# State-space phase: rectifier and three sums over positions on ScalarE, rows of B sent from the tile that is split

### What is the reference?

```python
h = _norm(x, (1, 2)) @ w_in.T + b_in           # mean and variance over positions and features
h0 = h
hc = conv1d(h, conv_w) + conv_b                # three taps along the positions
hc = silu(_norm(hc, (2,)))                     # mean and variance over positions, per feature
Bm = hc @ w_B.T + b_B;  Cm = hc @ w_C.T + b_C  # 16 states
Delta = softplus((hc @ w_d1.T + b_d1) @ w_d2.T + b_d2)
A_bar = exp(-Delta[..., None] * A)
BX = (Delta * hc)[..., None] * Bm[:, :, None, :]
states = associative_scan(A_bar, BX)           # s = A_bar * s + BX along the positions
y = einsum('blfn,bln->blf', states, Cm) + D * hc
out = _norm(y * silu(h0), (2,)) @ w_out.T + b_out + x
x = _layernorm(x + out)
```

### What was edited?

The rectifier of delta moves from VectorE (a tensor_scalar) to ScalarE (an activation). The sums over positions of the squares in both norms and of the convolution's output, which were reductions on VectorE, become accumulated outputs of ScalarE's activations; these sum over the whole free dimension, so each of the three activations is cut in four, one for each sequence. The separate tile `brow` for the rows of B goes, with the activation that wrote it: the store reads the first 16 partitions of `bcf`. GpSimd writes the remainder of the split to a new tile `rest` instead of into `bcf`.

```diff
--- before.py
+++ after.py
@@ -116,7 +116,7 @@
         drive_u = sb("drive_u", [128, 2, N])
         bcf = sb("bcf", [96, N])
         bc3 = sb("bc3", [96, 2, N], BF16)
-        brow = sb("brow", [STATES, 2, N])
+        rest = sb("rest", [96, N])
         bcopy = sb("bcopy", [128, 4, N])
         bx = sb("bx", [128, 4, N])
         state = sb("state", [128, 2, N])
@@ -140,8 +140,8 @@
         zero = tr("zero", "hpad")
         dzero = tr("dzero", "decay0 decay1")
 
-        vf = tr("vf", "sum sub ssum csum csub cssum clip relu")
-        sf = tr("sf", "sq lnv rstd h conv csq clnv crstd e1 ln1 sg1 e2 ln2 sg2 row bc hi absz ez lz mid")
+        vf = tr("vf", "sum sub csub clip")
+        sf = tr("sf", "sq lnv rstd h conv csq clnv crstd e1 ln1 sg1 e2 ln2 sg2 bc hi absz ez lz relu mid")
         pef = tr("pef", "mean var h conv bc z")
         gf = tr("gf", "cz silu gate r1 lo delta u")
 
@@ -200,8 +200,8 @@
                                 sp.wait_ge(load, 16)
                             sp.dma_start(xf[:, p, :], xres[:, ahead]).then_inc(load, 16)
                         if front and k == 12:
-                            sp.wait_ge(*sf.at("row", g + 1))
-                            sp.dma_start(S["rows"][q], brow[:, q, :]).then_inc(stored_b, 16)
+                            sp.wait_ge(*sf.at("bc", g + 1))
+                            sp.dma_start(S["rows"][q], bcf[0:STATES, :]).then_inc(stored_b, 16)
                         if main and k == 12:
                             here = at_columns(sp, g * N, N)
                             if begun(g - 1):
@@ -236,12 +236,11 @@
                         gp.tensor_tensor(b4(gate[:, q, :]), h0, b4(sig[:]), ALU.mult).then_inc(*gf.step("gate"))
                     if k == 14:
                         pool.wait_ge(*sf.at("hi", g))
-                        gp.tensor_tensor(bcf[:], bcf[:], bc3[:, q, :], ALU.subtract).then_inc(*gf.step("r1"))
+                        gp.tensor_tensor(rest[:], bcf[:], bc3[:, q, :], ALU.subtract).then_inc(*gf.step("r1"))
                     if k == 15:
                         pool.wait_ge(*sf.at("mid", g))
-                        gp.tensor_tensor(bc3[0:32, q, :], bcf[0:32, :], bc3[0:32, q, :],
+                        gp.tensor_tensor(bc3[0:32, q, :], rest[0:32, :], bc3[0:32, q, :],
                                          ALU.subtract).then_inc(*gf.step("lo"))
-                        pool.wait_ge(*vf.at("relu", g))
                         gp.tensor_tensor(delta[:, q, :], f2[:], f3[:], ALU.add).then_inc(*gf.step("delta"))
                     if k == 16:
                         pool.wait_ge(*gf.at("delta", g))
@@ -301,11 +300,11 @@
                     if k == 0:
                         pe.wait_ge(*vf.at("sum", g))
                         if begun(g - 1):
-                            pe.wait_ge(*vf.at("relu", g - 1))
+                            pe.wait_ge(*sf.at("relu", g - 1))
                         mm(pf[:, 0:NB], S["mean_all"][:], small[:, 0, :], start=True, stop=True
                            ).then_inc(*pef.step("mean"))
                     if k == 3:
-                        pe.wait_ge(*vf.at("ssum", g))
+                        pe.wait_ge(*sf.at("sq", g))
                         mm(pf[:, 0:NB], S["mean_all"][:], small[:, 1, :], start=True, stop=True
                            ).then_inc(*pef.step("var"))
                     if k == 5:
@@ -360,7 +359,9 @@
                         act.wait_ge(*vf.at("sub", g))
                         if begun(g - 1):
                             act.wait_ge(*gf.at("delta", g - 1))
-                        A(f2[:], f1[:], ACT.Square).then_inc(*sf.step("sq"))
+                        for b in range(NB):
+                            op = A(b4(f2[:])[:, b, :], b4(f1[:])[:, b, :], ACT.Square, accum_out=small[:, 1, b:b + 1])
+                        op.then_inc(*sf.step("sq"))
                     if k == 3:
                         act.wait_ge(*pef.at("var", g))
                         A(small[:, 2, :], pf[:, 0:NB], ACT.Ln, bias=S["eps"]).then_inc(*sf.step("lnv"))
@@ -376,12 +377,17 @@
                         op.then_inc(*sf.step("h"))
                     if k == 7:
                         act.wait_ge(*pef.at("conv", g))
-                        A(conv[:], pf[:], ACT.Identity, bias=W["conv_b"]).then_inc(*sf.step("conv"))
+                        for b in range(NB):
+                            op = A(b4(conv[:])[:, b, :], b4(pf[:])[:, b, :], ACT.Identity, bias=W["conv_b"],
+                                   accum_out=small[:, 4, b:b + 1])
+                        op.then_inc(*sf.step("conv"))
                     if k == 8:
                         act.wait_ge(*vf.at("csub", g))
-                        A(f2[:], f1[:], ACT.Square).then_inc(*sf.step("csq"))
+                        for b in range(NB):
+                            op = A(b4(f2[:])[:, b, :], b4(f1[:])[:, b, :], ACT.Square, accum_out=small[:, 5, b:b + 1])
+                        op.then_inc(*sf.step("csq"))
                     if k == 9:
-                        act.wait_ge(*vf.at("cssum", g))
+                        act.wait_ge(*sf.at("csq", g))
                         A(small[:, 6, :], small[:, 5, :], ACT.Ln, scale=1.0 / SEQ, bias=S["eps"]).then_inc(*sf.step("clnv"))
                         act.wait_ge(*sf.at("clnv", g))
                         A(small[:, 7, :], small[:, 6, :], ACT.Exp, scale=-0.5).then_inc(*sf.step("crstd"))
@@ -402,12 +408,8 @@
                     if k == 13:
                         act.wait_ge(*pef.at("bc", g))
                         if begun(g - 1):
-                            act.wait_ge(*gf.at("lo", g - 1))
-
-                        if begun(g - 2):
-                            act.wait_ge(stored_b, 16 * g - 16)
-                        A(brow[:, q, :], pv[0:STATES, :], ACT.Identity, bias=W["b_bc"][0:STATES, :]
-                          ).then_inc(*sf.step("row"))
+                            act.wait_ge(*gf.at("r1", g - 1))
+                            act.wait_ge(stored_b, 16 * g)
                         A(bcf[:], pv[0:96, :], ACT.Identity, bias=W["b_bc"]).then_inc(*sf.step("bc"))
                         if begun(g - 2):
                             act.wait_ge(*pec.at("c", SLOTS * (g - 1) - 1))
@@ -419,8 +421,9 @@
                         A(f2[:], f2[:], ACT.Exp, scale=-1.0).then_inc(*sf.step("ez"))
                         act.wait_ge(*sf.at("ez", g))
                         A(f2[:], f2[:], ACT.Ln, bias=1.0).then_inc(*sf.step("lz"))
+                        A(f3[:], pf[:], ACT.Relu, bias=S["b_delta"]).then_inc(*sf.step("relu"))
                         act.wait_ge(*gf.at("r1", g))
-                        A(bc3[0:64, q, :], bcf[0:64, :], ACT.Copy).then_inc(*sf.step("mid"))
+                        A(bc3[0:64, q, :], rest[0:64, :], ACT.Copy).then_inc(*sf.step("mid"))
 
                 def tail_act(k, g, q):
                     if k == 6:
@@ -477,26 +480,12 @@
                             dve.wait_ge(*gf.at("silu", g - 1))
                         V.tensor_tensor(b4(f1[:]), b4(xf[:, q, :]), over(pf[:, 0:NB]), ALU.subtract
                                         ).then_inc(*vf.step("sub"))
-                    if k == 2:
-                        dve.wait_ge(*sf.at("sq", g))
-                        V.tensor_reduce(small[:, 1, :], b4(f2[:]), AX, ALU.add).then_inc(*vf.step("ssum"))
                     if k == 8:
                         dve.wait_ge(*sf.at("conv", g))
-                        V.tensor_reduce(small[:, 4, :], b4(conv[:]), AX, ALU.add).then_inc(*vf.step("csum"))
-                        dve.wait_ge(*vf.at("csum", g))
                         SC(out=b4(f1[:]), in0=over(small[:, 4, :]), scalar=-1.0 / SEQ, in1=b4(conv[:]),
                            op0=ALU.mult, op1=ALU.add).then_inc(*vf.step("csub"))
-                    if k == 9:
-                        dve.wait_ge(*sf.at("csq", g))
-                        V.tensor_reduce(small[:, 5, :], b4(f2[:]), AX, ALU.add).then_inc(*vf.step("cssum"))
                     if k == 10:
                         V.tensor_scalar(b4(pf[:]), h0, -40.0, None, ALU.max).then_inc(*vf.step("clip"))
-                    if k == 14:
-                        dve.wait_ge(*sf.at("absz", g))
-                        if begun(g - 1):
-                            dve.wait_ge(*gf.at("delta", g - 1))
-                        V.tensor_scalar(f3[:], pf[:], S["b_delta"], 0.0, ALU.add, ALU.max
-                                        ).then_inc(*vf.step("relu"))
 
                 def tail_dve(k, g, q):
                     if k == 4:
```

### What does the profiler show before the change?

One profiled execution on the slowest core, in us unless ns is written; L12 is line 12 of the kernel. 1 busy time (PEld: TensorE's weight loads), 2 busy tenths in 40 slices (PEclk: granted clock), 3 DMA queues, 4 the chain that ended last, 5 costly groups with the idle time before them and its releaser, 6 DMA issues. The chain is left out here.

```text
span 3574.3 us, 44153 instructions
## 1 busy us (share of the span) xinstructions
PE 3130.4 (88%) x12438; PEld 1667.9 (47%) x12438; DVE 1776.5 (50%) x2639; ACT 2001.0 (56%) x3736; POOL 1151.1 (32%) x954
## 2 busy tenths in 40 slices
PE   3777777779999999976669999999998879999997
PEld 1333333247777777742224444444444634444443
DVE  2888888835555555559963333343333321111110
ACT  2666666636666666635557777777775523233322
POOL 2777767712222222236643333333332000000000
PEclk8898899979999999989889999999999989999999
DMA  5333433300000000001100000000000310000001
GB/s 209 115 123 116 129 121 122 118 21 18 21 16 21 21 16 21 19 24 44 52 35 11 13 15 16 13 13 18 13 13 26 124 40 18 21 23 18 18 21 59
DMA packets 100808, 167.55 MB, mean 47 GB/s; under 512 B 11520, under 2 KB 42384, under 8 KB 100240
## 3 DMA queue, kind: packets, MB, share of 16 engines
q1 hardware_dynamic: 100752, 166.88, 13.8%
HBM read 81.57 MB, written 4.72 MB: 24 GB/s over the span
## 5 line engine op out<-in xcount | busy, mean ns | idle before, releaser
L1356 POOL TENSOR_TENSOR d_pr<-d_pr,d_keep 128x512 f32<-128x512 f32 x256 | 320.1, 1271 | 566.8 <-ACT d_pr L1514 566.8
L771 POOL TENSOR_TENSOR b_pn<-b_e,b_inv 128x616 f32<-128x616 f32 x128 | 161.3, 1260 | 603.1 <-DVE b_inv L952 603.1
L261 POOL TENSOR_TENSOR a_bx<-a_bcopy,a_drive_u 128x512 f32<-128x512 f32 x256 | 319.9, 1266 | 19.1 <-DVE a_state L524 18.5
L524 DVE TENSOR_TENSOR_SCAN a_state<-a_decay,a_bx 128x512 f32<-128x512 f32 x256 | 310.9, 1214 | 1.7 <-POOL a_bx L261 1.3
L281 PE MATMUL a_py<-a_prod,consts 128*128 128x512 f32 x512 | 299.3, 670 | 3.8 <-DVE a_t L504 3.1
L453 ACT ACTIVATE a_decay<-a_delta,neg_a 128x508 f32<-128x508 f32 x256 | 174.4, 683 | 146.2 <-DVE a_state L524 145.9
L1909 PE MATMUL f_ph<-f_hb,wb 128*128 128x512 f32 x512 | 232.8, 599 | 6.3 <-ACT f_hb L1944 6.3
L1909 PE MATMUL f_ph<-f_ha,wb 128*128 128x512 f32 x512 | 230.2, 599 | 2.3 <-DVE f_ha L1973 2.3
L293 PE MATMUL a_pc<-a_bc,sel 96*128 96x512 bf16 x256 | 110.1, 430 | 128.1 <-DVE a_prod L530 126.6
L927 DVE TENSOR_REDUCE b_peak<-b_pscore 128x8 f32<-128x616 f32 x128 | 102.2, 799 | 214.4 <-PE b_pscore L808 214.4
L877 ACT ACTIVATE b_yy<-b_py,y_bias 128x154 f32<-128x154 f32 x512 | 169.0, 381 | 66.4 <-PE b_py L817 66.2
(11 more groups left out here) (282 smaller groups left out, 6576.7 us busy)
## 6 DMA issues: line engine op xcount, KB each, us to landing
a_bcopy<-rows SPq DMA_DIRECT2D x256, 256.0 KB, 3.3
wb<-in_wb SPq DMA_DIRECT2D x1, 6714.0 KB, 34.5
x<-in_x SPq DMA_DIRECT2D x1, 4096.0 KB
a_xf<-x SPq DMA_DIRECT2D x16, 256.0 KB, 3.8
a_xt<-x SPq DMA_DIRECT2D x16, 256.0 KB, 2.3
x<-a_xo SPq DMA_DIRECT2D x16, 256.0 KB, 3.7
b_xf<-x SPq DMA_DIRECT2D x32, 128.0 KB, 2.0
b_xt<-x SPq DMA_DIRECT2D x32, 128.0 KB, 2.0
```

Source lines behind the costliest of these rows:

```text
L261: gp.tensor_tensor(bx[:, k % 4, :], bcopy[:, k % 4, :], drive_u[:, p, :], ALU.mult).then_inc(*bxt.step("bx"))
L524: V.tensor_tensor_scan(state[:, j % 2, :], decay[j % 2][:], bx[:, j % 4, :], 0.0, ALU.mult, ALU.add).then_inc(*vs.step("scan"))
L771: gp.tensor_tensor(heads(pn[:, j % 2, :]), heads(e[:, j % 2, :]), over(inv[:, j % 2, :], CTX), ALU.mult).then_inc(*pnt.step("n"))
L1356: gp.tensor_tensor(half, half, keep[:].unsqueeze(1).to_broadcast([128, QP, SEQ]), ALU.mult).then_inc(*gmt.step(f"m{odd}"))
```

### How fast was the old version?

| what | value |
|---|---|
| time, median of 3 | 3569.23 us |
| profiled execution, its time and span | 3576.01 us, 3574.3 us |
| state-space phase | about 30 to 745 us of the span |
| one group, 400.00 to 442.06 us | 42.06 us |
| busy in that group: VectorE, TensorE, GpSimd, ScalarE | 36.78, 32.11, 29.84, 26.67 us |
| granted TensorE clock in that group | 0.91 |
| DMA in that group | 38% busy, 122 GB/s |

### What happened to the run time?

The kernel needs nearly the same time, 0.46% less.

The changed kernel takes 3552.91 us (median of 5 runs, 3552.19 to 3555.09), the kernel before 3569.68 us (5 runs): ratio 0.9954, 95% interval 0.9940 to 0.9969, so 16.8 us or 0.46% faster. The prediction's 3550 us was 3 us off, and 3534 to 3570 holds the time.

The account below looks back on a forecast made before the run. VectorE was taken to pace a state-space group (busy 36.78 of 42.06 us); 0.6 + 0.6 + 0.5 - 0.2 = 1.5 us a group, times 16 = 24 us, less some 5 for accumulated outputs, gave 3550 us, range 3534 to 3570.

Parts of the forecast that it names:

- The sums of squares: VectorE in the state-space phase: both sums run while VectorE paces and ScalarE has slack, each giving back about 0.6 us a group.
- The sum of the convolution: VectorE already waited 0.9 us for its input; the sliced evacuation ends 0.85 us later: 0 to 0.3 us lost a group.
- The idle time before the rectifier: VectorE's 4.1 us idle a group mostly becomes another wait; the output operation comes only about 0.5 us sooner.
- The price of the accumulated outputs: On ScalarE: 0.1 us for each of the last slices before a reader, taking some 5 us back in total.
- the step that the sum left out: No term for TensorE's clock: one group of 42.06 us was taken and its 1.5 us gain multiplied by 16.
- The way to a slower kernel that the prediction named: ScalarE: accumulated outputs cost 0.3 us or more each, late chain slips, +0.8 us a group, 3582 us; chance of slower 0.14.

### Why was the prediction right?

The prediction said 3550 us, a gain of 24 us less some 5; measured were 3552.91, a gain of 16.8 (0.46%, interval 0.31 to 0.60). The mechanism on VectorE and ScalarE was read rightly, but that the time came within 3 us was in part luck: two misses offset each other. The forecast came to 1.5 us a group less 0.3 for the accumulated outputs, 1.2 us; measured were 1.9 us wherever TensorE was not slow, some 30 us in 16 groups. And a slower TensorE clock, which the forecast left out, took about 12 us back.

**The main cause.** The time of a group is the distance between two starts of VectorE's output operation, which is executed once per group. Where TensorE kept its full clock ahead of the projection of B and C, a group takes 39.5 us instead of 41.4. The parts were built alone: with only the three sums moved a group took 40.3 us, with only the copy of the B rows removed 40.8 to 41.0, with only the rectifier moved 41.2, that is 1.1, 0.4 to 0.6 and 0.2 us, together 1.7 to 1.9. Two of the three sums stood on VectorE while it paced the group. The copy stood in a chain of some eleven ScalarE activations, from the evacuation of B and C to the factor of the output operation, which VectorE waits for.

**The sums of squares, said to give 0.6 us each: right.** With the three sums alone moved the group was 1.1 us shorter, and the third sum, measured by putting it back, is -0.1; so the two give 1.2 together. They were not built apart.

**The sum of the convolution, said to give nothing or lose up to 0.3: right.** VectorE's wait for the evacuation rose from 0.9 to 1.75 us, which is more than the 0.6 that the removed sum was worth. With it back on VectorE (in the changed kernel with added matmuls, told below) a group was 0.1 us shorter.

**The idle time before the rectifier, said to turn into another wait: right.** 3.5 us of idle time went from before the rectifier, 2.9 came before the output operation, in every group. The time from the evacuation of B and C to that operation fell from 7.50 to 6.74 us, 0.76 where 0.5 was forecast. The forecast 0.5 is the time for which the factor lay ready before VectorE took it (0.51 us before, 0.04 now); the other 0.3 is ScalarE's chain itself, 6.99 us before and 6.70 now, which the forecast held equal. With the rectifier alone moved, the kernel took 3566.86 us beside 3571.24: an idle time of 66.9 us in total was worth at most 4.4, as the profiled execution also had 2 slow groups and not 4.

**The price of the accumulated outputs, set at 0.1 us for the last slice of each operation, 5 us in the total: mis-sized.** Each accumulated output is an instruction of its own, ACTIVATION_READ_ACCUMULATOR, 186 to 212 ns. But it overlaps its neighbours: four slices of the square with their four reads take 431.37 - 430.09 = 1.28 us, 0.65 more than the one wide activation of 0.63, reads included; the forecast had 0.85 without the reads. Four slices of the convolution with reads take 1.51 us, as long as four slices of another activation (`hpad`) without reads, and 0.82 more than the one wide activation of 0.69. The squares gave their full 0.6 us each, so nothing of their reads reached the time; that ScalarE had slack there is the likely reason, and not shown by itself.

**The TensorE clock: the step that the sum left out.** The prediction took a window of 42.06 us for a group and multiplied one gain by 16, as if all groups were alike. In the kernel before, groups take 41.4 us, and 43.1 when TensorE's granted clock is at its lower level (1.2 GHz; 0.57 in the 4 us from 467 on) in the stretch ahead of the projection of B and C. That was so in 4 groups. In the changed kernel it was so in 12, each about 1.5 us longer than its 39.5: a pair of passes of the matmul that sums the products took 1.92 us there and not 1.02, and VectorE waited 1.6 us for TensorE. The bookkeeping of 12 steady groups, 3 of them slow before and 11 after, shows the price: they took 502.0 us before and 490.9 after, 11 us less. Without slow stretches they would be 12 x 41.4 = 496.8 and 12 x 39.5 = 474.0, 22.8 us less. So the clock took 12 us back. The rest of the phase's gain lies at its end (under 2 us) and at its start, where the first output operation comes at 140.1 instead of 146.0 us. About 1.7 of these 5.9 us are a slow stretch of the kernel before at 135 us, which the changed kernel didn't have; the other 4 were not taken apart, but with the copy alone removed that operation came at 141.5.

That it is the clock was shown, not only argued: 128 more matmuls in the phase, in the four slots ahead of that stretch (the C matmul issued three times with the same data), kept the clock at 1.00 there, all steady groups took 39.5 us and the kernel 3538.12 us, ratio 0.9906. The same matmuls in the kernel before took away only its own slow groups (all at 41.4, 3565.29 us beside 3570.21). A page of the Trainium skill, "TensorE: Matmul & The Clock Gate", section "A second HAM failure mode: psum-queue depth-cycling", tells of a kernel in which short idle times between groups of matmuls let the clock swing between half and full, and the loss is paid between bursts. The trace agrees in part: ahead of the slow stretch TensorE had gaps of 1.1 to 1.2 us in its slots. But a gap of the same 1.20 us also stood ahead of the stretch of the kernel before in which the clock stayed at 1.00, and here the loss shows in the matmuls' own durations.

**The way to a slower kernel that the prediction named** had each accumulated output cost a further 0.3 us and ScalarE's late chain slip behind VectorE. The reads take 0.2 us each but overlap, and the late chain ended 0.76 us sooner, not later.

**What stays open.** Why the slow stretch came in every fourth group before and in 12 groups in a row after is not shown. TensorE's activity in the stretch ahead of it hardly differs: in the kernel before it was busy 1.25 of the 3.0 us from 423 to 426, after which the clock stayed up, and 1.25 of the 3.0 us from 464 to 467, after which it fell; over the 27 us up to these same points it was busy 21.0 and 20.8 us. With one part of the change alone it came in 1 group (copy removed), 2 (rectifier moved) and 6 (sums moved), each counted in one execution. No single part of the change brings it into every group, and what sets its rhythm was not tried.

### What carries over to other kernels?

An idle time ahead of an instruction is worth removing only as far as the next wait allows: follow the engine that ends it to the next thing that it releases, as the 3.5 us before the rectifier gave 0.2. A reduction taken from the pacing engine is worth its time only where that engine doesn't wait for the reduction's input. And when other engines get shorter, look at the durations of a matmul in every group, not in one: a slow clock that comes once per group can take half of the gain back, and a few redundant matmuls into a bank that is rewritten anyway are a cheap test for it, and here a cheap cure.

### What did the runs show of the hardware that was not expected?

- More TensorE work made the kernel faster: with 128 added matmuls the changed kernel took 3538.12 us instead of 3552.91 (0.9906 of the kernel before instead of 0.9954).
- An accumulated output of ScalarE is a second instruction of 186 to 212 ns, yet the next slice begins before the read has ended, as the first rows and the last of a square in the changed kernel show:

```profile
430.09 0.31 ACT L363 ACTIVATE a_f<-a_f 128x128 f32<-128x128 f32 x1 [0.71 <-DVE a_f L481]
430.31 0.18 ACT L363 ACTIVATION_READ_ACCUMULATOR a_f<-a_f 128x1 f32 x1
430.40 0.29 ACT L363 ACTIVATE a_f<-a_f 128x128 f32<-128x128 f32 x1
...
431.18 0.19 ACT L363 ACTIVATION_READ_ACCUMULATOR a_f<-a_f 128x1 f32 x1
```

  The read starts 0.09 us before the slice has ended, and the next slice 0.09 us before the read has. The Trainium skill, "ScalarE: Activation LUTs", section "What ACT_TABLE_LOAD costs", has back-to-back activations overlap by about 93 ns. The trace agrees, with 0.09 us here between an activation and a read.
- The same stage, with the same matmuls ahead of it in program order, met the lower clock in 12 groups in a row in the changed kernel, in 4 groups before, and in 1, 2 and 6 groups with one part of the change alone, each in one profiled execution.
